# A decoder layer with routed experts: fixed order of steps, causal masks written by GpSimd, early experts in three parts, routing per batch

## What was changed

- The planner is gone; the order is a string of letters, each taking the next step of its track (w weighing, o turning of the outputs, e scores and exps, m maxima, r their load, a/k/v/s/c projections, splits, norms, routing).
- The mask matmuls on the scores are gone; GpSimd writes zeros into the diagonal block of the exps of each causal key tile (four heads at once), and the weighing waits for it. The mask of the maxima stays.
- Each of the batches 0 to 2 is chosen, placed and scattered by itself, one scatter behind each weighing (before: all 24 after batch 2, two behind each weighing).
- Early tiles are rounded down (two at least, four at most); expert 0 goes in two parts, expert 1 in the third, behind the ranking of the last batch, whose choice comes directly behind its routing.
- The last norm's scaling goes from VectorE to GpSimd; several constants and the expert biases b1 are loaded behind the first splits.

```diff
-class Planner:
-    HOP = 250
-    SOON = 60
-    LEAD = (1.5, 2.5)
...
+STEPS = (
+    "aavavammmmmmaamammrkmmmmeeeeeemmeremmwmeemwemweeeewememremeweemmwemwemeeweaeomewreeaoevweekwweeeoemeememeweemwemmwwammmr"
+    "oamsmmamseemeesmrkmemwmeemeeemsavmwrewmmessememmwemeoeaeekwmmemrwemmemweeemwemeammeeemammwmeemwmemweoeeewemmmreemeweoemw"
...
+    "wmceeveemmewweecveemoesmmekememwemecemmekmmwwmeeececeveemmewreeemmecwweemmeevememeewemmeewmecemmeeweemmeewememweeecmeewr"
+    "eecmmeeewemeemewceeemewemeeemwmemeeemewmeemwmeeemeememweeewemeeoreeweeeweeeeweeeeeweeeweeeeeweeeeweeeweeeeeweeeweeeoeeww"
+    "oocccccc")
+
...
+        if b < B - 1:
+            c_chain += [("choose", b), ("place", b)]
+    tracks = {"w": weighs, "o": turns, "e": main, "m": maxima, "r": [("rows_in", n) for n in range(len(UNIT_LIST))],
+              "a": a_chain, "k": k_chain, "v": v_chain, "s": s_chain, "c": c_chain}
+    order = [("load_x", 0), ("load_ctx", 0), ("load_res", 0), ("constants",), ("more_constants",)]
+    at = dict.fromkeys(tracks, 0)
...
+    for letter in STEPS:
+        ev = tracks[letter][at[letter]]
+        at[letter] += 1
+        order.append(ev)
...
+        elif k == "score" and ev[4] and UNIT_LIST[ev[1]][1] == 0:
+            order.append(("mask", *ev[1:3]))
...
+    rows, spread = [], []
+    for ev in order:
+        spread.append(ev)
+        if ev == ("split", 0, 3):
+            spread.append(("more_loads",))
+        if ev == ("max_parts", 3):
+            spread.append(("add_bias", 0))
+        if ev[0] == "place":
+            rows += [("scatter", ev[1] * QT + t, k) for t in range(QT) for k in range(2)]
+        if ev[0] == "weigh" and rows:
+            spread.append(rows.pop(0))
+    assert not rows
+    order = spread
+    for step, behind in ((("pads",), ("choose", B - 2)), (("first_row",), ("att_turn", B - 1, 1)), (("experts", 0), ("norm", B - 1, 1)), (("experts", 1), ("route", B - 1)),
+                         (("rank",), ("experts", 1)), (("experts", 2), ("rank",))):
+        order.insert(order.index(behind) + 1, step)
+    return order
...
-        first_rows = Routing(xres[:, :, :].rearrange("p q d -> p (q d)"), 0, LAST_BATCH)
+        batch_rows = [Routing(route_space, b * QT, (b + 1) * QT) for b in range(B)]
...
-            for n in ("sa_wo", "ca_wq", "ca_wo"):
-                sp.dma_start(w[n][:, :, :], a[n].rearrange("(c p) n -> p c n", p=P)).then_inc(const_in, 16)
-            sp.dma_start(router_w[:, :, :], a["router_w"].rearrange("(c p) n -> p c n", p=P)).then_inc(const_in, 16)
-            for i, n in enumerate(("sa_bo", "ca_bo")):
-                sp.dma_start(out_b[:, i, :], a[n].rearrange("(o n) -> o n", o=1).to_broadcast([P, D])).then_inc(const_in, 16)
-            for i, n in enumerate(("ln1_g", "ln1_b", "ln2_g", "ln2_b", "ln3_g", "ln3_b")):
-                sp.dma_start(ln_gb[:, i, :], a[n].rearrange("(o n) -> o n", o=1).to_broadcast([P, D])).then_inc(const_in, 16)
-            sp.dma_start(router_b[:, :], a["router_b"].rearrange("(o n) -> o n", o=1).to_broadcast([P, E])).then_inc(const_in, 16)
-
             for ev in ORDER:
...
+                elif k == "more_loads":
+                    for n in ("sa_wo", "ca_wq", "ca_wo"):
+                        sp.dma_start(w[n][:, :, :], a[n].rearrange("(c p) n -> p c n", p=P)).then_inc(const_in, 16)
+                    sp.dma_start(router_w[:, :, :], a["router_w"].rearrange("(c p) n -> p c n", p=P)).then_inc(const_in, 16)
+                    for i, n in enumerate(("sa_bo", "ca_bo")):
+                        sp.dma_start(out_b[:, i, :], a[n].rearrange("(o n) -> o n", o=1).to_broadcast([P, D])).then_inc(const_in, 16)
+                    for i, n in enumerate(("ln1_g", "ln1_b", "ln2_g", "ln2_b", "ln3_g", "ln3_b")):
+                        sp.dma_start(ln_gb[:, i, :], a[n].rearrange("(o n) -> o n", o=1).to_broadcast([P, D])).then_inc(const_in, 16)
+                    sp.dma_start(b1[:, :], a["e_b1"]).then_inc(b1_in, 16)
+                    sp.dma_start(router_b[:, :], a["router_b"].rearrange("(o n) -> o n", o=1).to_broadcast([P, E])).then_inc(const_in, 16)
...
+                for i in range(EARLY_LEAST):
+                    sp.dma_start(slots_dram[bass.ds(end + i * P, P), :], pad_rows).then_inc(early_pads_out, 16)
+            sp.wait_ge(early_pads_out, 16 * EARLY * EARLY_LEAST)
...
+                elif k == "mask":
+                    n, kt = ev[1:]
+                    pool.wait_ge(a_free, NO.a["score", n, kt, score_groups(0, kt)[-1], True] + 1)
+                    diagonal = probs[NO.tile[n, kt] % 2][:, :, kt * P:(kt + 1) * P]
+                    nc.gpsimd.affine_select(out=diagonal, in_=diagonal, compare_op=ALU.is_ge, fill=0.0, base=0,
+                                            pattern=[[0, G], [1, P]], channel_multiplier=-1).then_inc(masked, 1)
...
+                    b = t // QT
+                    if t % QT == 0 and kk == 0:
+                        pool.wait_ge(slots_ready, 2 * (b + 1))
+                        pool.wait_ge(kept, NO.ln[b, 1] + 1)
+                    pool.indirect_dma_start(out=slots_dram, out_offset=bass.IndirectOffsetOnAxis(ap=batch_rows[b].slot_i[:, kk, t % QT:t % QT + 1], axis=0),
...
-                                                start=True, stop=bool(kind))
-                        if kind == 0:
-                            last = nc.tensor.matmul(bank[:, i * cols:i * cols + P], ident_b[:, :], mask_k[:, :], start=False, stop=True)
+                                                start=True, stop=True)
...
+                    pe.wait_ge(a_free, max(NO.a["score", n, kt, js, True], NO.a["values", b, kind, kt // 2]) + 1)
+                    if not kind:
+                        pe.wait_ge(masked, NO.masks[n, kt] + 1)
...
-                    expert_tiles(pe, early, e, lambda g, i: multiply_tile(pe, early, e, g))
+                    pe.wait_ge(w_in[expert_of(part)], 32)
+                    early_part(pe, part, lambda g: multiply_tile(pe, early, expert_of(part), g))
...
-                        sc.wait_ge(moe_const, 32)
+                        sc.wait_ge(b1_in, 16)
...
+                    if part < 2:
+                        early_part(dve, part, lambda g: finish_tile(dve, early, expert_of(part), g))
+                    else:
+                        finish_tile(dve, early, 1, first_of_second(dve))
+                        count_tiles(dve)
+                        early_part(dve, 3, lambda g: finish_tile(dve, early, 1, g))
...
-                    if on_vector(b, kind):
-                        dst = x2_all[:, b * QT:(b + 1) * QT, 0:D]
-                        gam, bet = (ln_gb[:, 2 * kind + i:2 * kind + i + 1, :].to_broadcast([P, QT, D]) for i in range(2))
-                        dve.wait_ge(centred, QT * (m + 1))
-                        nc.vector.tensor_tensor(yk[:, :, :], yk[:, :, :], gam, ALU.mult).then_inc(scaled, 1)
-                        dve.wait_ge(scaled, m + 1)
-                        nc.vector.tensor_tensor(yk[:, :, :], yk[:, :, :], bet, ALU.add).then_inc(y_ready, 1)
-                        dve.wait_ge(y_ready, m + 1)
-                        nc.vector.tensor_copy(dst, yk[:, :, :]).then_inc(kept, 1)
...
-                    align_step(nc.vector.tensor_scalar(early_f[:, :], early_f[:, :], float(P - 1), None, ALU.add))
                     align_step(nc.vector.tensor_copy(early_tiles_i[:, :], early_f[:, :]))
                     align_step(nc.vector.tensor_scalar(early_tiles_i[:, :], early_tiles_i[:, :], 7, None, ALU.arith_shift_right))
-                    align_step(nc.vector.tensor_scalar(early_tiles_i[:, :], early_tiles_i[:, :], 1, EARLY_TILES, ALU.max, ALU.min))
+                    align_step(nc.vector.tensor_scalar(early_tiles_i[:, :], early_tiles_i[:, :], EARLY_LEAST, EARLY_TILES, ALU.max, ALU.min))
...
+        def early_head(eng):
+            return eng.value_load(early_first_i[0:1, 2:3], min_val=EARLY_LEAST - 1, max_val=EARLY_TILES - 1)
...
+        def early_part(eng, part, body):
+            if part == 0:
+                with eng.Fori(0, early_head(eng)) as i:
+                    body(nc.s_assert_within(eng.snap(i), 0, EARLY_TILES - 2, skip_runtime_bounds_check_because="it has at most EARLY_TILES"))
+            elif part == 1:
+                body(nc.s_assert_within(eng.snap(early_head(eng)), EARLY_LEAST - 1, EARLY_TILES - 1,
+                                        skip_runtime_bounds_check_because="it has at most EARLY_TILES"))
+            else:
+                first = eng.value_load(early_first_i[0:1, 1:2], min_val=EARLY_LEAST, max_val=EARLY_TILES)
+                with eng.Fori(part - 2, early_tiles(eng, 1)) as i:
+                    body(nc.s_assert_within(eng.snap(first + i), EARLY_LEAST, EARLY * EARLY_TILES - 1,
+                                            skip_runtime_bounds_check_because="each of the first experts has at most EARLY_TILES"))
...
+        def choose_last(dve):
+            dve.wait_ge(v_free, NO.v["route", B - 1] + 1)
```

(167 more changed lines are left out.)

411 lines of the change are left out of this document (57 added, 354 removed).

## What the kernel has to compute

```python
def attn(q_in, k_in, v_in, ..., causal):
    scores = einsum('bqhd,bkhd->bhqk', Q, Kp) / sqrt(HD)
    if causal:
        scores = where(tril(ones((Sq, Sk))), scores, -inf)
    a = softmax(scores, axis=-1)
    return einsum('bhqk,bkhd->bqhd', a, V).reshape(Bq, Sq, Dm) @ wo + bo

def moe(x, rw, rb, w1, b1, w2, b2):
    p = softmax(x @ rw + rb)
    topw, topi = top_k(p, 2);  topw = softmax(topw)
    h = gelu(x @ w1[e] + b1[e]);  eo = h @ w2[e] + b2[e]      # for each expert e
    return sum over the two chosen e of topw * eo[e]

x = layernorm(x + attn(x, x, x, ..., True))
x = layernorm(x + attn(x, ctx, ctx, ..., False))
x = layernorm(x + moe(x))
```

## Baseline

| | |
|---|---|
| median of the runs | 1112.58 us |
| profiled execution, its own time | 1113.5 us |
| its span | 1111.8 us |
| busy: TensorE, VectorE, ScalarE, GpSimd | 1020.5, 562.8, 588.8, 306.6 us (92%, 51%, 53%, 28%) |
| TensorE busy in 28 to 83 us, 83 to 140 us | 48.98 of 55, 48.88 of 57 us |
| TensorE busy in 140 to 280 us, 560 to 700 us | 137.48 of 140, 135.05 of 140 us |
| TensorE busy in 740 to 760, 760 to 780, 780 to 800 us | 16.82, 8.83, 11.77 of 20 us each |
| TensorE busy in 890 to 1050 us | 160.00 of 160 us |
| mask matmuls on the scores (L1045) | 256, last at 526.7 us |
| SyncE's issues of constants (L739 to L753), ahead of the first restack (L778) | until 14.9 us; 18.78 us |

### Its profile

One profiled execution on the slowest core, in us unless ns is written; L12 is line 12 of the kernel. 1 busy time (PEld: TensorE's weight loads), 2 busy tenths in 40 slices (PEclk: granted clock), 3 DMA queues, 4 the chain that ended last, 5 costly groups with the idle time before them and its releaser, 6 DMA issues.

```text
span 1111.8 us, 19112 instructions
## 1 busy us (share of the span) xinstructions
PE 1020.5 (92%) x6320; PEld 593.4 (53%) x6321; DVE 562.8 (51%) x922; ACT 588.8 (53%) x1201; POOL 306.6 (28%) x416
## 2 busy tenths in 40 slices
PE   5899799999999999999999999996688899999976
PEld 3445445334336534344433333322678899999965
DVE  3542566876665767766775766842231121121126
ACT  2264363776765676766566666664233344433462
POOL 7633622405104712103233022361022011111114
PEclk9899999999999999999999999999789899999988
DMA  8634222004105202103503021021112053125134
GB/s 226 162 100 123 66 70 78 20 1 116 30 2 132 69 2 58 30 2 101 174 2 86 1 58 29 20 92 53 53 48 84 13 194 123 49 90 182 43 101 141
DMA packets 71650, 83.98 MB, mean 76 GB/s; under 512 B 10657, under 2 KB 65185, under 8 KB 71457
## 3 DMA queue, kind: packets, MB, share of 16 engines
q1 hardware_dynamic: 66080, 65.79, 20.9%
q0 software_dynamic: 5504, 17.34, 4.6%
HBM read 38.89 MB, written 12.36 MB: 46 GB/s over the span
## 4 chain that ended last, share of the span: by engine, by line
PE 80%; ACT 6%; DVE 5%; DMA 4%; issue 2%; SPq 2%; POOL 1%; ACTq 0%; POOLq 0%; DVEq 0%
PE o_bank L1057 15%; PE v_slot L1470 11%; PE a_bank L1042 11%; PE v_slot L1015 9%; PE a_bank L1462 9%; PE a_bank L983 6%; ACT probs L1170 4%; PE a_bank L998 3%; PE v_slot L1019 3%; PE o_bank L1462 3%; DVE max_q L1227 3%; PE v_slot L1079 2%; DMA inputs<-slots_in 2%; PE v_slot L1065 1%; PE v_slot L1020 1%
## 5 line engine op out<-in xcount | busy, mean ns | idle before, releaser
L1227 DVE TENSOR_REDUCE max_q<-v_slot 128x1 f32<-128x1024 f32 (+3 forms) x352 | 398.5, 1171 | 152.6 <-PE v_slot L1015 90.1
L1170 ACT ACTIVATE probs<-a_bank 128x512 f32<-128x512 f32 (+1 forms) x688 | 361.7, 592 | 176.7 <-PE a_bank L1042 115.8
L1042 PE MATMUL a_bank<-q_stack_cross,k_stack_cross 99*128 99x512 bf16 x512 | 165.7, 384 | 5.8 <-ACT probs L1170 4.0
L1476 ACT ACTIVATE hidden<-a_bank,b 128x128 f32<-128x128 f32 x216 | 79.2, 367 | 160.5 <-PE a_bank L1462 149.0
L1015 PE MATMUL v_slot<-k_stack_cross,q_stack_cross 96*128 96x512 bf16 x512 | 152.0, 382 | 4.0 <-DVE max_q L1227 2.9
L1057 PE MATMUL o_bank<-probs,v_cross 128*32 128x512 f32 x1024 | 136.4, 604 | 6.0 <-ACT probs L1170 3.2
L1462 PE MATMUL a_bank<-x_col,stack_or_weights 128*128 128x128 f32 x864 | 114.4, 285 | 18.7 <-ACTq L1192 15.7
L1470 PE MATMUL v_slot<-stack_or_weights,hidden 128*128 128x256 f32 x576 | 130.3, 379 | 0.0
L1462 PEld LDWEIGHTS a_bank<-x_col,stack_or_weights 128*128 128x128 f32 x864 | 110.6, 201 | 21.1 <-ACTq L1192 16.1
L1042 PEld LDWEIGHTS a_bank<-q_stack_cross,k_stack_cross 99*128 99x128 bf16 x512 | 46.5, 97 | 136.7 <-ACT probs L1170 89.7
L1470 PEld LDWEIGHTS v_slot<-stack_or_weights,hidden 128*128 128x128 f32 x576 | 106.6, 190 | 13.0
(11 more groups left out here) (237 smaller groups left out, 1153.4 us busy)
## 6 DMA issues: line engine op xcount, KB each, us to landing
stack_or_weights<-in_e_w SPq DMA_DIRECT2D x16, 1024.0 KB, 7.7
stack_or_weights<-parts SPq DMA_DIRECT2D x96, 128.0 KB, 2.4
k_stack_cross<-parts SPq DMA_DIRECT2D x96, 128.0 KB, 2.4
q_stack_cross<-parts SPq DMA_DIRECT2D x48, 128.0 KB, 2.4
inputs<-in_ctxT POOLq DMA_DIRECT2D x4, 1024.0 KB, 7.3
y_got<-token_out SPq DMA_DIRECT2D x16, 256.0 KB, 6.2
x_slots<-slots_in SPq DMA_DIRECT2D x30, 129.0 KB, 2.1
inputs<-in_xT POOLq DMA_DIRECT2D x4, 512.0 KB, 4.7
```

What stands on the lines that cost most here:

```text
L1042: last = nc.tensor.matmul(bank[:, i * cols:(i + 1) * cols], lhs, q_stack[kind][0:KM, G * u + j, q0:S], start=True, stop=bool(kind))
L1170: nc.scalar.activation(probs[tile % 2][:, js[0]:js[-1] + 1, q0:S], a_bank[at % AS][:, 0:len(js) * (S - q0)].rearrange("p (j t) -> p j t", ...
L1227: nc.vector.tensor_reduce(most, rows, X, ALU.max, negate=True).then_inc(v_free, 1)
L1476: nc.scalar.activation(hidden[:, f, :], h_bank[f % HB][:, 0:P], ACT.Gelu, bias=b1[:, bass.ds(e * FC + f, 1)]).then_inc(flow.gelu_done, 1)
```

## On the chip

The edit saved 6.2% of the run time.

The changed kernel takes 1044.2 us (1043.24 to 1045.18) against 1113.2 for the kernel before: a ratio of 0.938 (95% interval 0.9358 to 0.9402), 69 us less. The forecast was 1078 us, with 1060 to 1096 as its range: the direction was right, half of the gain was missing.

The account below looks back on a forecast made before the run. TensorE, over 96% busy in attention, plus the hole before the experts were taken to set the end: 1112.6 - 14 + 4 - 23 - 6 - 2 - 3 = 1068.6, with 9 taken back 1078 us, range 1060 to 1096.

Parts of the forecast that it names:

- Nine microseconds were taken back: On the sum of 1068.6 us: part of a freed PE slot usually turns into waits on exps or maxima, 9 us back.
- The masks: Attention: 256 mask matmuls at 0.055 us leave TensorE, 14 us gained; 4 us charged for waits on GpSimd's 64 writes.
- The hole between attention and experts: Last weighing to expert start: slot loads fit beneath attention, b1 loads at the start; some 11 of 34 us remain, 23 gained.
- One tile less: Early expert tiles: whole tiles only drop padding in the middle of two experts, likeliest one tile less, 0.8 x 7.2 = 6 us.
- The seam behind the early tiles: Expert work, the second seam, around 860 us: 2 us gained.
- the start: Kernel start: the later constants give 3 us.
- The way to "slower": Attention: masks queue on GpSimd behind splits, norms, scatters, stopping weighing and scores; 64 x 0.9 us lost, 1126 us; slower 0.04.

## Looking back

### Why the forecast was right in direction and wrong in size

The main cause of the result is the new order of the steps. Alone in the kernel before it brings 32 of the 69 us (1113.6 to 1081.5), and it is also what makes the masks on GpSimd a gain at all: with the old order they cost 61 us (1113.6 to 1175.0), with the new one they save 7.2 (1051.4 to 1044.2). The changed kernel with the order of before put back takes 1159.3 us. The early scatters of batches 0 and 1 are second, 13.5 us (1057.7 when held back), then the masks with their 7.2, then the late constants, 3.8 us (1048.0 when put back). These were measured in two different kernels and need not add up; they leave 12 us to the rest (b1 loaded early, the early tiles in three parts, routing per batch, the interplay), which was not taken apart.

- **The order of the steps was priced at nothing. This is the step that failed.** The forecast said that TensorE sets the pace, over 96% busy, and so counted only what it no longer has to do. But at 96% to 98% busy the kernel still lost time: the order alone brought the last score from 762.1 to 727.6 us with nearly the same matmuls up to it (4358 and 4346). Of these 34.5 us, 15.7 were idle time in sight (43.8 to 28.1 us), and 18.8 lay inside the busy time (718.3 to 699.5 us). A matmul's busy time includes its tail (0.22 us for a mask matmul, where the next one starts after 0.055), so by these two figures an estimate is that a stall of up to 0.16 us between matmuls does not show. What shows such stalls is the number of matmuls done in equal windows: in 193 to 527 us 2069 before and 2136 with the new order alone. What they waited for is not shown: the waits of the weight loads for exps and maxima fell from 153 to 129 us, but how much of that is on the path stays open. Which exchanges of steps did it stays open too; only the whole list was exchanged.
- **Nine microseconds were taken back** because a freed slot usually turns into another wait. Of the 14 us priced for the mask matmuls 7.2 came through, so with the new order at most 7 were taken back; with the old order the same move cost 61 us. What becomes of a freed slot hung on the order, and the forecast had no term for it.
- **The masks: 14 us off TensorE, 4 back as waits, 10 net; measured 7.2.** From the first causal to the last context score it was 11.1 us (678.1 with the masks on TensorE, 667.0 without); 2.2 were lost ahead of it in a longer wait for a restack. The price of one, 0.055 us by the starts, stood up as a ceiling: it was not the 0.2 us that the busy column shows. The Trainium skill ("TensorE: Matmul & The Clock Gate", section "Wait — 56ns, not 53.3ns?") has 55.6 ns from start to start for 128 columns at 2.4 GHz; the trace agrees, 0.05 to 0.06 us. GpSimd needed 0.635 us for a write instead of the 1.16 us taken from another operation of the same shape.
- **The hole between attention and experts: 23 us forecast, 15.7 found.** Its mechanism was right: ten serial loads that waited for late scatters, and biases behind them. The size failed at where the hole begins: the forecast took 754 us, where the chain of waits goes over to DMAs, for the last weighing, but TensorE's timeline has weighings until 764.5 us, beneath those loads. The hole was 24 us (764.5 to 788.2), not 34, and 10.4 us remain from the last score to the first expert matmul (26.1 before). With the scatters held back alone, TensorE still began the first expert layer 10.4 us after the last score, but stood idle for 15.2 us instead of 3.1 ahead of the second. So the early scatters closed only that part; the other part fits the early load of the biases b1, which had no run of its own.
- **One tile less: 6 us forecast, 0 found.** 576 second-layer matmuls, 36 tiles, in both kernels. Whether the early rounding up had wasted nothing for these tokens, or what rounding down saved came back as padding at the end, is not shown; the tile's price was right (7.25 us from one tile to the next in both kernels).
- **The seam behind the early tiles and the start: 2 and 3 us forecast, 1.7 and 3.8 found.** From the end of the last early second layer to the next tile's first matmul it was 6.2 us (858.7 to 864.9) before and 4.5 us (791.5 to 796.0) after. The seam in the middle of the early tiles, which the forecast had no term for, shrank by more, from 7.4 us (819.1 to 826.5) to 3.6 (749.9 to 753.4). With the new wait of 3.1 us ahead of the first second layer, the time from the first expert matmul to the end went from 323.6 to 320.5 us.
- **The way to "slower" was real**, with its mechanism and a little more than its price (64 x 0.9 = 58 us): masks queued behind splits, 61 us with the masks alone, and TensorE stood idle for 45.6 us waiting for GpSimd. It was given a chance of 4%, and the one figure beside it was a GpSimd 28% busy. That share says nothing on what stands ahead in the queue when a mask is due. It was the order of steps that decided between +61 and -7.

The kernels with the masks on GpSimd and the old order paid twice. With the masks alone TensorE's granted clock was 0.79 on the average in 104 to 193 us, where it was idle for a quarter of the time. Part of that time was at 1.2 GHz: two maxima matmuls that took 0.61 us ahead of an idle stretch of 2.6 us took 1.06 us behind it. The Trainium skill ("TensorE: Matmul & The Clock Gate", section "What's actually happening") tells of two clock levels, set by how busy the engine has been. The windows agree in the main: with the new order alone it was 1.00 in 193 to 527 us, where TensorE was never idle for long. But the idle share alone does not give the level: in 56 to 104 us the kernel with the masks alone had 34.59 us busy of 48 and still 0.93.

### What to carry to other kernels

Where several engines run one list of steps, price the list itself: count the matmuls done in equal windows, or compare the busy time of the same matmuls. Here a window 98.5% busy had room for 3.2% more matmuls, and up to the last score the busy time of nearly the same matmuls fell by 2.6%. Work moved to an engine with spare time is priced by what stands ahead of it in that engine's queue at the moment when it is due; try a new list together with the move, as here the same move cost 61 us with one list and saved 7 with another. A chain of serial small loads behind a routing is best shortened at its beginning, by sending off early what is known early.

### What the runs showed of the hardware

GpSimd's select over 128x512 f32 took 0.635 us, its two-input subtract of the same shape 1.156 us. A mask therefore cost about half of the nearest row. Ten loads of 129 KB, each waited for by SyncE before the next one, took 28.1 us (697.04 to 725.11) in the changed kernel, beneath the attention: 2.0 to 2.2 us each but for one of 3.4, and 0.7 between them. In the kernel before, mostly in the open, they took 26.3 us (756.31 to 782.61). TensorE's matmuls showed both clock levels: two of 96x512 in 0.61 us at the one, in 1.06 at the other.
